# Whole-row targets at 1.3 quads per step, with ten blocks in flight, in a fused graph kernel

### What is the reference?

```python
def reference(x, adj, edge_table, w_ih, w_hh, b_ih, b_hh, W, a):
    T = edge_table.reshape(n, n, h)
    agg = jnp.einsum('ij,jh,ijh->ih', adj, x, T)
    gi, gh = agg @ w_ih.T + b_ih, x @ w_hh.T + b_hh
    r, z = sigmoid(ir + hr), sigmoid(iz + hz)
    x = layernorm(x + (1.0 - z) * tanh(in_ + r * hn) + z * x)
    e_new = x @ W.T
    e = where(adj > 0, leaky_relu(e_new @ a1 + (e_new @ a2).T), -9e16)
    return layernorm(x + relu(softmax(e) @ e_new))
```

### Which lines change?

The step of quad m was m+1 up to quad 22, and 23, 24, 25, 25, 26 for the last five. It is now the first step g for which 1.3 g, rounded down, is over m. That gives two quads instead of one in steps 4, 7, 10, 14, 17 and 20, and the last quad in step 22. Up to step 10, 13 quads are done instead of 10, up to step 22 it is 28 instead of 22. `t_dense` holds ten blocks instead of eight, so ten loads can be under way or waiting for use.

```diff
-DENSE_BUFFERS = 8
+DENSE_BUFFERS = 10
 B_ROUND_STEPS = (11, 12, 14, 15, 17, 18, 20, 21)
+QUAD_PACE = 13, 10
...
-    QUAD_STEPS = [m + 1 if m < 23 else (23, 24, 25, 25, 26)[m - 23] for m in range(QUADS)]
+    QUAD_STEPS = [min(g for g in range(ALL) if g * QUAD_PACE[0] // QUAD_PACE[1] > m) for m in range(QUADS)]
```

### What did one profiled run look like?

The page is one execution under the profiler, slowest core; times in us unless marked ns, Lnnn a source line. Parts: engine busy times, 40 slices in busy tenths (PEclk is TensorE's granted clock), DMA queues, the critical chain, the costliest instruction groups (busy, mean ns, idle before and its releaser), DMA issues.

```text
span 234.9 us, 3678 instructions
## 1 busy us (share of the span) xinstructions
PE 154.8 (66%) x1327; PEld 99.3 (42%) x1327; DVE 130.7 (56%) x268; ACT 114.4 (49%) x264; POOL 121.8 (52%) x143
## 2 busy tenths in 40 slices
PE   1017113013968795996339596988949999998982
PEld 0015100002745493763036263444525655566572
DVE  5997100190416806969490859395565497009685
ACT  4793212003419580361504765667927683713660
POOL 3777777751737665347736646662743420004083
PEclk9999999999965679569555759799997999999998
DMA  5999522121929392575717768757937991000001
GB/s 181 325 371 399 167 56 56 47 53 31 363 62 361 95 368 66 193 239 199 234 37 258 179 198 230 273 184 220 318 112 252 324 377 26 1 6 0 0 0 45
DMA packets 22291, 40.57 MB, mean 173 GB/s; under 512 B 3408, under 2 KB 4944, under 8 KB 22272
## 3 DMA queue, kind: packets, MB, share of 16 engines
q1 hardware_dynamic: 18592, 32.78, 38.9%
q0 software_dynamic: 3680, 7.54, 13.7%
HBM read 40.05 MB, written 0.26 MB: 172 GB/s over the span
## 4 chain that ended last, share of the span: by engine, by line
PE 57%; issue 29%; DMA 5%; DVE 4%; ACT 2%; SPq 1%; another core or an unknown queue 1%; POOLq 0%; POOL 0%; DVEq 0%
PE ps_agg L1031 26%; PE ps_r L979 10%; PE ps_z L979 9%; DMA t_dense<-in_T 3%; PE ps_a L961 2%; DMA x_facts<-in_x 2%; PE ps_sx L949 1%; DVE scratch L682 1%; PE ps_a L938 1%; ACT hot L759 1%; PE ps_z L930 1%; PE ps_agg L990 1%; DVE perm L688 1%; PE ps_b L949 1%
## 5 line engine op out<-in xcount | busy, mean ns | idle before, releaser
L1031 PE MATMUL ps_agg<-hot,rows 128*128 128x100 f32 (+1 forms) x230 | 70.0, 452 | 29.3 <-issue 29.3
L431 DVE TENSOR_TENSOR t_dense<-t_dense,ps_x 128x1024 f32<-128x1024 f32 x56 | 66.7, 1217 | 30.1 <-DMA t_dense<-in_T 27.5
L346 POOL DMA_INDIRECT rows<-in_T,idx x64 | 61.8, 965 | 37.6 <-issue 20.6
L346 POOL DMA_INDIRECT rows<-in_T,s_row x51 | 48.2, 946 | 44.1 <-PE ps_agg L1031 19.4
L1031 PEld LDWEIGHTS ps_agg<-hot,rows 128*128 128x128 f32 x230 | 44.9, 247 | 50.2 <-issue 40.2
L979 PE MATMUL ps_r<-t_dense,adj_d 128*4 128x128 f32 x512 | 28.0, 328 | 21.9 <-issue 21.4
L763 ACT ACTIVATE hot<-hot,ones 128x400 f32<-128x400 f32 (+3 forms) x33 | 32.1, 972 | 14.4 <-remote 13.4
L759 ACT ACTIVATE hot<-ps_key,s_top 128x400 f32<-128x400 f32 x51 | 26.6, 595 | 22.8 <-PE ps_agg L1031 16.3
L759 ACT ACTIVATE hot<-ps_key,top 128x100 f32<-128x100 f32 x64 | 17.0, 342 | 36.8 <-PE ps_agg L1031 18.4
L979 PEld LDWEIGHTS ps_r<-t_dense,adj_d 128*4 128x4 f32 x512 | 15.5, 97 | 34.9 <-issue 32.9
L979 PE MATMUL ps_z<-t_dense,adj_d 128*4 128x128 f32 x384 | 22.0, 340 | 10.0 <-issue 9.7
(11 more groups left out here) (188 smaller groups left out, 166.6 us busy)
## 6 DMA issues: line engine op xcount, KB each, us to landing
t_dense<-in_T SPq DMA_DIRECT2D x56, 512.0 KB
adj_j<-in_adjT SPq DMA_DIRECT2D x4, 256.0 KB, 3.9
rows<-in_T,idx POOLq DMA_INDIRECT x64
adj_i<-in_adj SPq DMA_DIRECT2D x1, 1024.0 KB
rows<-in_T,s_row POOLq DMA_INDIRECT x51
x_facts<-in_x SPq DMA_DIRECT2D x1, 256.0 KB, 4.0
x_t<-in_xT SPq DMA_DIRECT2D x1, 256.0 KB
out_x<-t_dense SPq DMA_DIRECT2D x4, 64.0 KB, 1.5
```

What stands on the lines that cost most here:

```text
L346: return pool.indirect_dma_start(to, None, T, bass.IndirectOffsetOnAxis(ap=at, axis=0))
L431: dve.tensor_tensor(t_dense[:, b, :, :], t_dense[:, b, :, :], ps_x[:, :].unsqueeze(1).to_broadcast([P, BLOCK, TILES * H]), ALU.mult).then_ ...
L1031: last = pe.matmul(ps_agg[:, columns], rows[:, g % ROW_BUFFERS, k, :], hot[:, g % HOT_BUFFERS, k, 0:columns.stop - columns.start], start=F ...
```

### How long did it take before?

| | before |
|---|---|
| median of 3 runs | 235.53 us (235.12 to 236.19) |
| profiled execution, its own time | 236.88 us |
| its span in the trace | 234.9 us |
| TensorE busy | 154.8 us (66%) |
| VectorE busy | 130.7 us (56%) |
| ScalarE busy | 114.4 us (49%) |
| GpSimd busy | 121.8 us (52%) |
| moved by DMA | 40.57 MB, mean 173 GB/s |
| dense loads | 56 of 512 KB |
| VectorE's waits for dense loads | 27.5 us in 10 waits |

### Did it help?

The kernel now needs 1.0% more time.

| | before | after |
|---|---|---|
| median (18 runs of each) | 236.0 us | 238.64 us |
| ratio to before | | 1.0104 (95%: 1.007 to 1.0137) |
| profiled execution, its own time | 236.88 us | 237.35 us |
| its span | 234.9 us | 235.4 us |
| TensorE / VectorE busy | 154.8 / 130.7 us | 152.2 / 130.1 us |

The change makes the kernel 1.0% slower, about 2.5 us. The profiled execution of the changed kernel is one of its quicker ones (236.71 to 241.39 us over all), and that of the kernel before is one of the slower ones, so the two traces differ by only 0.5 us. They show well where the expected gain went.

The account below looks back on a forecast made before the run. No single engine was taken to bound the stretch; late dense targets decide near the end. 16.4 us saved, less 7.5 us exposed VectorE work and 1.4 us for coarser waits, gives 7.5 us saved: 228.0 us, between 220.0 and 236.5.

Parts of the forecast that it names:

- Step 1: Steps 23 to 26: a 25.8 us stretch less 9.4 us for gathered batches, so up to 16.4 us goes.
- Step 2: Near the end dense targets decide: the chain that ended last goes through a 6.95 us wait for a dense load.
- Step 3: Six quads moved before step 23: TensorE's 10.9 us hidden, half of VectorE's 15 us exposed (7.5), 1.4 us for coarser waits.
- Step 4: Middle: loads are the limit; six exposed quads cost 19.5 us against 16.4 saved, 238.6 us; chance 0.14 for slower.
- the time after the sums stays: After the sums: the roughly 28 us of gates, attention and norms stay.

### Why was the prediction wrong?

It said 228.0 us, 7.5 us faster; the kernel came out 1.0% slower, about 2.5 us.

**The main cause of the outcome: the six quads (24 of the 112 dense targets) cost TensorE about as much in the middle of the kernel as they had cost at the end, so moving them could win nothing.** In the traces, TensorE needed 28.6 us before the change from its start on the gathered batch of step 22 (batch 22) to the end of its last batch, and 20.8 us after it, when the six quads no longer stood there: 7.8 us less. But it began that batch at 189.0 us instead of 180.8 us, 8.2 us later. Two runs price the same thing. With the changed pace kept and 12 of 16 matmuls left out in six quads of steps 4 to 20, all loads and multiplications still running, the kernel took 231.0 us instead of 238.6 us; against the kernel before, measured beside each, that is 0.9853 and 1.0104, about 5.9 us. With the dense work of the last six quads left out of the old kernel (all loads and multiplications, and also three quarters of the matmuls), it took 230.0 us against 236.3 us, a ratio of 0.9755, 5.8 us less. The interval of the first ratio is 2.2% wide, so these runs show two prices of about the same size. They don't show which is the larger, and where the measured 2.5 us come from stays open. That TensorE's matmuls hold up the middle is shown for the changed kernel; for the kernel before it was not tried.

**Step 1, "up to 16.4 us goes" from steps 23 to 26: mis-sized twofold, and this alone turned the sign.** The prediction took a stretch of 25.8 us less 9.4 us for its gathered batches, and measured the stretch from the moment VectorE had made batch 22 (171.6 us) to the moment TensorE began batch 26 (197.4 us). The two ends are on different engines. TensorE began batch 22 only at 180.8 us, 9.2 us after it was made. That backlog isn't removed by moving later quads, and 16.4-9.2 is 7.2 us, near the 7.8 us by which TensorE's last stretch did shrink. With 7.8 us in place of 16.4 us the prediction's own sum is 7.8-7.5-1.4, 1.1 us slower instead of 7.5 us faster.

**Step 2, the 6.95 us load in the chain of waits as what decides near the end: half right.** In the old trace TensorE waited for a dense block only 0.41 us after 57 us. With ten dense buffers at the old pace VectorE's waits for loads halved (27.5 to 13.3 us) and the time stayed (ratio 0.9998). But loads were close behind: with three quarters of the last six quads' matmuls alone left out, nothing was gained (238.1 us), as TensorE then waited 1.3 us for VectorE and 2.0 us without a named cause on these quads, and 1.6 us more went to a lower granted clock behind these gaps. In that stretch two paths were nearly level.

**Step 3, the price in the middle ("both have idle time in those steps"): the mechanism was wrong, and the size near by luck.** The prediction charged half of VectorE's 15 us and 1.4 us for a coarser order of waits, 8.9 us, and took TensorE's share, 10.9 us at the lower clock, as hidden. TensorE began batch 22 8.2 us later, so 8.9 us is near, but TensorE's matmuls were most of it: with VectorE's work left as it was and only matmuls left out, about 5.9 us came back. What VectorE and the loads added on top was not tested. TensorE was busy 16.43 of 20 us from 60 to 80 us, which looks like room. The room was not used. Over the stretch that the quads were moved to, 57 to 170 us, TensorE's busy time (first figure behind the length) was before and after

```profile
57.00:170.00 113.00, 87.97 (x819) 57.46 (x812) 67.51 (x112) 61.44 (x134) 66.18 (x69) 0.74 0.66 212
57.00:170.00 113.00, 85.92 (x941) 58.49 (x938) 76.21 (x119) 58.65 (x130) 63.14 (x67) 0.77 0.77 248
```

so it was idle 25.0 us before and 27.1 us after. By 170 us it had then summed four quads more and one gathered batch fewer, and its idle time had grown. Most of these gaps are put down to issue, which is time in which the profile shows nothing that the engine waits for. In them TensorE starts a single matmul about every 0.7 us or a small multiple of it. They come with running gathers: with at most two gathers in a batch the issue time fell from 45.3 to 10.8 us on the three main lines, and the kernel took 177.8 us.

**Step 4, the rival (loads as the limit all through the middle, 238.6 us): the right time for the wrong reason.** The run with all loads and fewer matmuls took 231.0 us, so the loads didn't hold the middle at 238.6 us. The rival took 323 GB/s as the most that the DMA engines could do; they moved 327 GB/s at a share of 0.91 from 100 to 120 us, and VectorE waited less for dense loads than before, 11.6 us instead of 27.5 us. What held was the forecast that the time after the sums stays: 25.5 us of the span before and 25.6 us after lie behind the last batch (the prediction had put it at roughly 28 us).

### What carries over to other kernels?

A stretch that ends on one engine has to be measured on that engine alone: when the consumer runs 9 us behind the producer, a wait of the producer (or one that the chain of waits names) can be cut in half for nothing. Before work is moved into an engine's idle time, look at what ends that idle time: gaps put down to issue were not free slots here. A gain and the cost set against it have to be sized with the same care: here a cost of about the right size stood against a gain twice too large. Two short experiments answer the question before any tuning: leave the work out at the place it leaves, and leave it out at the place it goes to. Look at the trace of such a run as well: gaps that it opens can lower the granted clock and take the saving back, as one of them did here (4.50 us for a batch of 2.95 us).

### What did the runs show of the hardware?

In these traces TensorE's matmuls slow down while GpSimd starts one gather after another for some time. In the kernel after, GpSimd's timeline has eight gathers in a row, 1.25 us apart:

```profile
167.29 0.95 POOL L347 DMA_INDIRECT rows<-in_T,s_row  x1 [2.46 <-PE ps_agg L1032]
168.54 0.95 POOL L347 DMA_INDIRECT rows<-in_T,s_row  x1 [0.30 <-issue]
...
176.04 0.94 POOL L347 DMA_INDIRECT rows<-in_T,s_row  x1 [0.30 <-issue]
185.65 0.95 POOL L347 DMA_INDIRECT rows<-in_T,s_row  x1 [8.67 <-PE ps_agg L1032]
```

and TensorE's timeline beside it:

```profile
170.31 1.60 PE L980 MATMUL ps_r<-t_dense,adj_d 128*4 128x128 f32 x41
172.94 0.29 PE L980 MATMUL ps_r<-t_dense,adj_d 128*4 128x128 f32 x2 [1.03 <-issue]
173.66 0.27 PE L980 MATMUL ps_r<-t_dense,adj_d 128*4 128x128 f32 x1 [0.42 <-issue]
...
178.64 1.03 PE L980 MATMUL ps_r<-t_dense,adj_d 128*4 128x128 f32 x12 [0.33 <-issue]
```

The row begins at 167.3 us, TensorE slows at about 172 us, and it is quick again at 178.6 us, 1.7 us after GpSimd was done with the last gather of the row. The DMA engines had no dense load left by then and stood at a share of 0.24 from 171 to 179 us, so heavy traffic isn't what slows it there. The single gathers and pairs after 185 us leave TensorE without a gap, and so does the row of four from 157.31 us. The longest slow stretch is in both kernels, from about 23 to 56 us beside an unbroken row of gathers from 6 to 51 us, with one matmul in 1.4 to 3.5 us. In the same row TensorE was still quick from 17.0 to 22.7 us, 11 us and more behind its start, so running gathers aren't enough by themselves.

ScalarE shows the same spacing in that row, from 22 to 42 us, so it is not TensorE's alone:

```profile
24.61 0.29 ACT L772 ACTIVATE scratch<-adj_j 128x100 f32<-128x100 int32 x1 [0.51 <-issue]
25.33 0.20 ACT L772 ACTIVATION_READ_ACCUMULATOR scratch<-adj_j 128x1 f32 x1 [0.43 <-issue]
26.72 0.29 ACT L772 ACTIVATE scratch<-adj_j 128x100 f32<-128x100 int32 x1 [1.19 <-issue]
```

Just before, from 20.23 us, it started the same instructions 0.1 to 0.2 us apart. VectorE started eight short instructions within 1.0 us from 45.65 us, beside the same row.

That the slow stretch outlasts the gathers' spans fits the Trainium skill, Perfetto Trace Analysis, DMA Instruction — SWDGE (GPSIMD): the end that the profiler shows for such an instruction is the end of writing descriptors, not of the transfer. The trace after agrees for one gather: its span on GpSimd ends at 186.60 us, and VectorE, waiting for its data, starts on them at 188.93 us, 2.3 us later.

What in the gathers holds TensorE back (their descriptors, their own traffic, something that instruction issue shares with them) stays open; that was not tried. That the slow stretches cost more than any placement of the quads did here is likely from the run with half of the gathers (177.8 us), but not shown apart from its having less to fetch.
